# Identity matmuls into unused banks at five stage openings and ahead of the first expert

**Profile.** The page is one execution under the profiler, slowest core; times in us unless marked ns, Lnnn a source line. Parts: engine busy times, 40 slices in busy tenths (PEclk is TensorE's granted clock), DMA queues, the critical chain, the costliest instruction groups (busy, mean ns, idle before and its releaser), DMA issues. The chain is left out here.

```text
span 2769.5 us, 40603 instructions
## 1 busy us (share of the span) xinstructions
PE 2297.8 (83%) x15191; PEld 1110.9 (40%) x15232; DVE 1988.8 (72%) x3776; ACT 1474.9 (53%) x2007; POOL 889.5 (32%) x946
## 2 busy tenths in 40 slices
PE   6887589999999999778655974999999999874695
PEld 2333344344344343446543751223222222264474
DVE  7999877677777776746683327899999999467232
ACT  6776355546456445333522221788888888652231
POOL 4666311011101101210264443660633510135444
PEclk8999789999999999899867995999999999976898
DMA  3000011011110110000212322213031130021233
GB/s 111 0 0 0 20 31 31 8 31 24 23 25 16 31 24 9 3 4 1 82 36 81 91 87 62 48 32 58 13 57 34 28 61 14 14 86 37 86 94 127
DMA packets 234915, 112.04 MB, mean 40 GB/s; under 512 B 179040, under 2 KB 219232, under 8 KB 234720
## 3 DMA queue, kind: packets, MB, share of 16 engines
q1 hardware_dynamic: 225504, 90.29, 14.2%
q0 software_dynamic: 9216, 19.15, 2.0%
HBM read 32.42 MB, written 35.03 MB: 24 GB/s over the span
## 5 line engine op out<-in xcount | busy, mean ns | idle before, releaser
L2664 DVE TENSOR_REDUCE full_mxh<-full_p 128x1 f32<-128x512 f32 x1024 | 622.8, 678 | 33.1 <-PE full_p L2755 33.1
L2599 ACT ACTIVATE full_PT<-full_p 128x1024 f32<-128x1024 f32 x512 | 524.2, 1024 | 132.7 <-PE full_p L2767 120.5
L2755 PE MATMUL full_p<-full_KT,full_QT 48*128 48x512 bf16 x1024 | 349.9, 396 | 20.3 <-issue 15.5
L1044 DVE TENSOR_TENSOR mqa_sums<-mqa_sums,mqa_pT 128x1024 f32<-128x1024 f32 x224 | 308.9, 1419 | 55.8 <-ACT mqa_pT L950 43.4
L950 ACT ACTIVATE mqa_pT<-mqa_pS 128x1024 f32<-128x1024 f32 x224 | 220.7, 1023 | 215.2 <-PE mqa_pS L1205 143.8
L2784 PE MATMUL full_pO<-full_PT,full_V 128*9 128x256 f32 x4096 | 317.8, 382 | 10.7 <-ACT full_OT L2581 7.7
L2767 PE MATMUL full_p<-full_QM,full_KT 64*128 64x512 bf16 x1024 | 310.5, 384 | 0.8 <-DMA full_QM<-full_Q 0.8
L1205 PE MATMUL mqa_pS<-mqa_qT,mqa_kT 128*128 128x512 f16 x1152 | 279.6, 381 | 6.9 <-ACT mqa_pT L950 5.6
L859 POOL TENSOR_TENSOR mqa_q<-mqa_qn,mqa_q 128x1024 f16<-128x1024 f32 x32 | 76.7, 2397 | 602.4 <-DVE mqa_q L1020 602.4
L1827 ACT ACTIVATE moe_QKV<-moe_ps 128x512 f32<-128x512 f32 (+1 forms) x192 | 99.3, 526 | 264.9 <-PE moe_ps L2189 263.4
L1224 PE MATMUL mqa_pO<-mqa_pT,mqa_kv 128*64 128x512 f32 x896 | 218.4, 609 | 0.0
(11 more groups left out here) (430 smaller groups left out, 3829.2 us busy)
## 6 DMA issues: line engine op xcount, KB each, us to landing
moe_rows<-rows_in SPq DMA_DIRECT2D x32, 264.0 KB, 4.3
moe_W<-in_moe_w SPq DMA_DIRECT2D x32, 256.0 KB, 3.3
parts<-zeros SPq DMA_DIRECT2D x32, 256.0 KB, 4.2
rows_in<-zeros SPq DMA_DIRECT2D x20, 264.0 KB, 4.9
moe_HA<-parts SPq DMA_DIRECT2D x8, 512.0 KB, 6.5
moe_odd<-parts SPq DMA_DIRECT2D x8, 512.0 KB, 7.2
parts<-moe_y,moe_place POOLq DMA_INDIRECT x160, 2.2
moe_rows<-rows_in SPq DMA_DIRECT2D x16, 132.0 KB, 4.4
```

The lines of the kernel that those rows point to most:

```text
L1044: dve.tensor_tensor(total, total, exps(g, half), ALU.add).then_inc(s["summed"], 1)
L2599: act.activation(PT[:, j % 4, :], p2[:, 2 * (j % 2):2 * (j % 2) + 2, :].rearrange("p a c -> p (a c)"), ACT.Exp).then_inc(s["exped"], 1)
L2664: dve.tensor_reduce(mxh[:, u % 2, j // 2, 1 - j % 2, half:half + 1], bank_of(key), AX.X, ALU.max)\
L2755: pe.matmul(bank_of(key), QT[rows, b % 2, pr, bass.ts(qt, P)], KT[rows, b % 2, pr, bass.ts(half, 512)], start=True, stop=True).then_inc(s[ ...
```

**Old kernel.**

| what | value |
|---|---|
| time, median of 3 | 2768.92 us (2768.14 to 2771.08) |
| the profiled execution | 2771.2 us, span 2769.5 us |
| PE busy | 2297.8 us, 83% |
| DVE busy | 1988.8 us, 72% |
| ACT busy | 1474.9 us, 53% |
| mean granted clock of PE | 0.914 |

**Task.**

```python
x = x + scan(_layernorm(x), ...)
x = x + _L0_ffn_ref(_layernorm(x), ...)         # x @ int4(kernel) + bias + (x @ a) @ b
x = x + _L0_attn_b_ref(_layernorm(x), ...)      # causal attention, 16 heads, one key head
x = x + _L0_ffn_ref(_layernorm(x), ...)
x = x + _L1_attn_a_ref(_layernorm(x), ...)      # causal attention, one head of 128
x = x + _L1_ffn_ref(_layernorm(x), ...)         # attention over 4 rows, then 8 experts, top 2
x = x + _L1_attn_b_ref(_layernorm(x), ...)      # full attention, 16 heads of 8
x = x + _L1_ffn_ref(_layernorm(x), ...)
```

**Modification.** A helper multiplies the bf16 identity by itself, repeated to 512 columns, into a bank that nobody reads before the stage's own matmuls open it afresh. It is called at the start of PE's program in five functions (8, 13, 12, 13 and 13 times), a second time in `ffn` ahead of the wait for `weff_made` (5 times), and in `experts` ahead of the first `rows_turned`, behind a new wait of PE for `sent` (9 times).

```diff
+    def keep_busy(self, pe, bank, n):
+        moving = self.identb[:].rearrange("p (o c) -> p o c", o=1).to_broadcast([P, 4, P])
+        for _ in range(n):
+            pe.matmul(bank, self.identb[:], moving, start=True, stop=True)
...
# ffn
+                core.keep_busy(pe, pY[:, 2, :], 8)
                 pe.wait_ge(s["loaded"], 16 * 3)
...
                 turn(1)
                 turn(2)
+                core.keep_busy(pe, pY[:, 2, :], 5)
                 pe.wait_ge(s["weff_made"], 1)
...
# causal_mqa
             def _(pe):
+                core.keep_busy(pe, pS[:, 1, 1, :], 13)
...
# causal_single
+                core.keep_busy(pe, pS[:, 1, 512:1024], 12)
                 pe.wait_ge(s["loaded"], 48)
...
# experts
             def _(pe):
+                core.keep_busy(pe, ps[:, 7, :], 13)
...
+                pe.wait_ge(s["sent"], 16 * 2 * TILES)
+                core.keep_busy(pe, ps[:, 5, :], 9)
                 rows_turned(0)
...
# full_attention
+                core.keep_busy(pe, p2[:, 3, :], 13)
                 pe.wait_ge(s["loaded"], 16 * 6)
```

**After the run.**

| | before | after |
|---|---|---|
| median | 2769.85 us | 2760.80 us |
| range of 10 runs each | 2768.14 to 2772.29 | 2759.1 to 2763.8 |
| span of the profiled execution | 2769.5 us | 2758.9 us |
| PE busy | 2297.8 us | 2318.2 us |
| mean granted clock | 0.914 | 0.924 |

The account below looks back on a forecast made before the run. Each opening was taken as bound by a serial path of DVE, PE, then ACT and DVE, with PE starting at half clock. Terms summed to 15 to 16 us; 13 taken off gave 2756 us, range 2750 to 2764.

Parts of the forecast that it names:

- That the rise falls into the fillers: Stage openings: PE's clock, rising 4.6 to 5.9 us after steady work began, rises before the first real matmul.
- The fillers' own length: Stage openings: 0.4 us per filler at the low clock, so 12 or 13 keep PE busy about 5 us.
- The fear that fillers overrun the waits: Nine and thirteen fillers overrun at low clock; stages start 0.5 to 1 us late, 2775 us; slower given 0.03.
- the clock fell 2.6 us or more after work stopped: Read from the trace before: PE's clock falls 2.6 us or more after steady work stops.
- The openings' sum: Openings, ffn stages and first experts: halves of slow stretches, less ACT and DVE pacing, 15 to 16 us together.
- Ahead of the first expert: Nine fillers delay rows up to 0.8 us, bring the rise about 2 forward; net nothing to 0.5 us each.
- from the openings' sum to the whole kernel: Whole kernel: 15 to 16 us if every rise comes in time, of which 13 were taken off the time.

**Why the prediction was right, and what it left out.**

The forecast was 2756 us, 13 less than the 2769 of before, within 2750 to 2764; measured were 2760.8, 9.05 less than the 2769.85 of before. The direction, the mechanism and the range held, the size was over by 4 us.

**The cause.** The change, fillers of identity matmuls in PE's idle time ahead of the stages, saves 9.05 us because PE's clock now rises during idle time ahead of a stage instead of some us into the stage's own work. In the attention with one key head it was full 13.3 us earlier (from about 340.3 against 353.6; 1.2 of them because the stage's transposes began earlier themselves), the same eight transposes went from 1.97 to 1.09 us, and the opening was 3.53 us shorter. With the same number of added matmuls, each of 8 columns and so over in 0.49 us instead of 4.25, the clock rose at 352.9 and the kernel took 2774.4 us beside 2770.1 of the kernel before: nothing was gained. With half the fillers (2.72 us, and 3.43 us of idling behind them) it took 2772.3.

**That the rise falls into the fillers.** Right in the main, but it did not hold everywhere. The prediction took 4.6 to 5.9 us for the rise from the trace of before, counted from where PE's work became steady: about 4.6 from 1488.95 to near 1493.6 ahead of the first expert, 5.9 from 347.66 to 353.6 in the one-key attention. In the trace of after the same thirteen fillers saw it 2.6 us (one-key attention), 5.2 (full attention) and 6.0 us (first experts' opening) after they began. In the experts' openings it came 0.1 us, and ahead of their first experts 0.7 us, after the real transposes had begun. In the first ffn the clock fell again from about 316 to 323 us, around a stretch where PE idled several times, and in the second from 1156 to 1163; the last rise came 1.17 and 2.25 us into the ffn products, where it had come 4.5 us into them. In the full attention it came at the end of the thirteen, PE idled 1.21 and 0.74 us, and the clock fell once more for 3.4 us. Five more fillers there closed the first of these gaps, and that kernel took 2758.1 us, an advantage within the intervals.

The fillers' own length was put at about 5 us for 12 or 13, from an estimate of 0.4 us for each at the low clock. The estimate took a filler for half an f32 matmul's work, and the runs show that ratio: between 1189.60 and 1193.15, at 0.50 in the trace of before, four f32 matmuls of 512 columns took 3.55 us, 0.89 each, and a filler, bf16 and of as many columns, took 0.44 at 0.50 (5.71 us for thirteen). PE's timeline of the kernel before, in the one-head attention:

```profile
1189.60 2.05 PE L1415 MATMUL single_pX<-single_uT,single_Wq 128*128 128x512 f32 x2
1191.44 1.92 PE L1415 MATMUL single_pX<-single_uT,single_Wk 128*128 128x512 f32 x2
1193.15 1.11 PE L1419 MATMUL single_pX<-single_Wv,single_uT 128*128 128x128 f32 x8
```

So the length fits where the clock is low, but the fillers shrink once it is full: thirteen took 4.25 us in the one-key attention, and 2.96, 0.23 each, in the first experts' opening of the kernel run without the fillers ahead of the first expert, where the clock had not yet fallen when they began. They ended 2.88 us too early there, the clock fell as the real work began, and the opening won 0.5 us. So how much of this opening's worth arrived went with the moment at which the clock fell: 2.25 us with the fall at 1319.9, before the fillers, and 0.5 with it at 1326.9, behind them.

The fear that fillers overrun the waits and make the stages late did not come true in the openings: PE's first real matmul comes 11.06 us after the last of the stage before in the one-key attention and 10.76 in the one-head attention, with fillers as without.

The prediction also read from the trace of before that the clock fell 2.6 us or more after work stopped. It did so ahead of the one-key attention (at 336.5, the last matmul of the first ffn having ended at 333.90) and at 1326.4 and 1698.4, 2.7 and 4.4 us after PE's last work. Elsewhere the same trace shows less: 2.4 us at 1138.7, after work that ended at 1136.22, and falls behind shorter gaps, after work had resumed: in the one-key attention PE idled 1.86 us up to 543.33, and the clock fell at about 544.7, with PE busy again, and the same happened near 739 (1.86 us up to 738.65, fall at about 739.3). PE's timeline and the stretch of the kernel before:

```profile
330.92 2.98 PE L262 MATMUL ffn_pY<-ffn_weff,ffn_uT 128*128 128x128 f32 x24
...
543.33 2.48 PE L1193 MATMUL mqa_pX<-mqa_Wout,mqa_oT 128*128 128x128 f32 x16 [1.86 <-DVE mqa_oT L1061]
```

```profile
544.00:547.00 3.00, 3.00 (x17) 2.05 (x17) 2.97 (x4) 0.00 (x0) 0.00 (x0) 0.62 0.00 0
```

**The openings' sum, 15 to 16 us with the first experts.** The start of each DVE instruction, compared between the two profiles, gives 16.5: ffn 1.43 and 1.28 (predicted 1.5 each), one-key attention 3.53 (2.5), one-head attention 2.24 (2), experts' openings 2.25 and 2.79 (2.5 each), full attention 1.63 (2.5), first experts 0.57 and 0.77 (0 to 0.5 each). The terms are off by up to 1 us each and cancel. That the sum came out so near is luck. Part of the second experts' 2.79 may be the profile's luck too, since kernels with no fillers there, or with fillers of 8 columns, also gained in that stage, 2.7 to 3.4 us between 2409 and 2545.

**Ahead of the first expert.** Nine fillers were put ahead of the first expert's rows, and the forecast was a delay of up to 0.8 us against an earlier rise, for a small net. The delay was right (0.82), and the net nearly so (forecast 0 to 0.5 us each, 0.58 and 0.77 in the profile). The first rows landed 3.02 us after their load was issued (1485.93 to 1488.95 before), as the prediction had it. The rise was read a little early (near 1493.4; the stretch's 0.56 gives 1493.6) and moved by more than the 2 us forecast: it came 4.7 us behind the first matmul on the rows before, and 0.7 behind it after. With this part taken out the kernel took 2760.6 us beside 2760.8, so its worth can't be told from nothing.

**The step that missed: from the openings' sum to the whole kernel.** The sum of 15 to 16 us lacks a term. The prediction took 2 to 3 us off it for rises that come late, and nothing for what the stages do behind their openings. In the profiles 5.9 us were given back there. The clearest case is the end of the one-head attention, where PE idles for about 2 us in both programs (DVE computes row statistics first, for 1.64 us in the trace of after, and then makes the copy that PE waits for). Busy time by stretch of the kernel before, around that gap:

```profile
1301.00:1304.00 3.00, 1.20 (x8) 1.07 (x9) 2.93 (x13) 0.52 (x1) 0.00 (x0) 1.00 0.00 0
1304.00:1307.00 3.00, 3.00 (x18) 2.19 (x17) 2.35 (x6) 1.14 (x4) 0.00 (x0) 1.00 0.00 0
```

And of the kernel after, around the same gap:

```profile
1293.00:1296.00 3.00, 1.02 (x9) 0.78 (x8) 2.90 (x14) 0.43 (x3) 0.00 (x0) 1.00 0.00 0
1296.00:1299.00 3.00, 3.00 (x11) 1.89 (x10) 1.21 (x3) 0.70 (x2) 0.00 (x0) 0.50 0.00 0
```

The same gap was followed by full clock before and by half clock after, and cost 1.66 us. In the two other profiles with the fillers in all openings it came again, 1.67 us each, and in four with fillers that were small, halved, in one place alone or absent it did not (0.01). So this part of the return goes with the openings' fillers. That it is the earlier arrival, and not something else that these three kernels share, is argued and not shown: they reach the place 6.4 to 7.6 us earlier than the kernel before, one profile each. Another 2.40 us went in the full attention, where PE waited 1.97 us for a transposed load instead of 0.84 and the clock stood at 0.50 behind it from 1797.7 to 1801.1, where it had stayed at 1.00 before; the kernel with 8-column matmuls waited 2.40 us and lost 2.45 at the same place, the one with 18 fillers in the full attention lost 0.47, and four others at most 0.04, one of them with all the openings' fillers. So this loss does not go with the fillers.

**What is still open.** The kernel with 8-column matmuls is 4.3 us (1.4 to 6.6) slower than the kernel before, and its mean granted clock over the timed runs is 0.9145 against 0.9167. A mere delay of 1.3 us in DVE's chain, with PE's program untouched, put steps of 1 to 4 us at the same places behind it in its profile, yet cost only 1.6 us in the time. So lateness alone can make steps in a profile, but at the median it does not explain this kernel's time. What the added instructions cost by themselves, and whether the change pays it too, was not isolated. That the profile of the kernel before is itself the odd one in the routing and in the second experts' stage rests on one profile of it.

**What to carry to other kernels.**

Where PE opens a stage after a long wait, read the granted clock of its first matmuls: half of the slow stretch, less what other engines pace, is an estimate of what work in the idle time can win, if it lasts long enough and ends just ahead of the real work; in the one-key attention half of the 8.6 slow us is 4.3, and 3.53 were won. Here 2.7 us of it won nothing in the time, and 4 to 6 us won 1.4 to 3.5 us for an opening. Count it in time and not in matmuls: here thirteen of them lasted 5.7 us at the low clock and 3.0 at the full one, and then ended 2.9 us too early and won 0.5. Count nothing as banked until the end of the kernel: the gap of 1.97 us at the end of the one-head attention was followed by 1.00 before, the one of 1.98 after by 0.50, and a third of the gain was given back in the profile. One profile against one profile misleads at this size, as places without any change moved by 1 to 4 us; judge by timed runs and by what several kernels' profiles share.

**What the runs showed of the hardware.**

- The clock fell behind some gaps of under 2 us and not behind others. PE idled 1.98 us at the same point of the one-head attention after the change and 1.97 before it; before the change the next three us were at 1.00, after it at 0.50. Behind a gap of 1.86 us in the one-key attention of the kernel before it fell too, 1.4 us after PE had resumed at 543.33.
- In the one-head attention the loss came whole or not at all: the fall cost 1.66, 1.67 and 1.67 us in three different kernels, and the place lost 0.01 in four others.
- The same matmuls took about half the time at full clock: thirteen fillers 5.71 us where the granted clock was 0.50, 2.96 where it was 1.00.
- One kernel's times spread about as far as the whole gain: the one with the fillers in the one-key attention alone ran from 2763.9 to 2772.3 us in ten runs, the kernel before beside it from 2768.6 to 2776.0 in nineteen.
